# The low half of an LSTM state as a two-column scan, with the output gate's tanh written twice

### Which function is being tuned?

```python
def step(carry, xp):
    h, c = carry
    gates = xp + h @ W_hh.T
    i, f, g, o = jnp.split(gates, 4, axis=-1)
    c = jax.nn.sigmoid(f) * c + jax.nn.sigmoid(i) * jnp.tanh(g)
    h = jax.nn.sigmoid(o) * jnp.tanh(c)
    return ((h, c), h)
```

### What does the change do?

The low part is computed by one tensor_tensor_scan over two columns. Its state starts at 1.0; at each column it is multiplied by data0 and data1 is subtracted. The first column has data0 = tanh_o and data1 = -1, which gives 1 + tanh_o; the second has data0 = tanh_c and data1 = the high part, which gives the low part. data0 must hold both tanhs side by side, so ScalarE computes the output gate's tanh twice: into SBUF as before, and into a PSUM bank beside tanh_c. The instruction that wrote o_twice is gone. c_twice has a PSUM bank of its own; the bank that held the transposed rows is given up, and the transposes go into the output gate's bank of the tile to come. h_parts has four columns for each slot (-1, high, first scan output, low).

```diff
@@ -350,6 +350,7 @@
+    HIGH, LOW = 1, 3
@@ -357,12 +358,12 @@
         tanh_o = ph.sb("tanh_o", [P, 1])
-        o_twice = ph.sb("o_twice", [P, 1])
         terms = ph.sb("terms", [P, 2])
-        cell = ph.ps("cell", [P, 2])
-        c_twice, tanh_c = cell[:, 0:1], cell[:, 1:2]
+        c_twice = ph.ps("c_twice", [P, 1])
+        both_tanh = ph.ps("both_tanh", [P, 2])
+        tanh_o_beside, tanh_c = both_tanh[:, 0:1], both_tanh[:, 1:2]
-        h_parts = ph.sb("h_parts", [P, NH, 2], F16)
+        h_parts = ph.sb("h_parts", [P, NH, 4], F16)
...
-        tp = ph.ps("tp", [P, P])
...
@@ tensor, in beside(v) @@
-                    nc.tensor.transpose(tp[:, :], row[:, :], T.ident[:, :]).then_inc(transposed, 1)
+                    if t >= 2:
+                        pe.wait_ge(tanh_o_beside_ready, (t - 1) * P)
+                    nc.tensor.transpose(gate_o[t % 2][:, :], row[:, :], T.ident[:, :]).then_inc(transposed, 1)
...
                         if t >= 2:
-                            pe.wait_ge(tanh_o_ready, (t - 1) * P)
+                            pe.wait_ge(tanh_o_beside_ready, (t - 1) * P)
@@ scalar, in step(n) @@
                 nc.scalar.activation(tanh_o[:, :], gate_o[t % 2][:, i:i + 1], ACT.Tanh,
                                      scale=unscale).then_inc(tanh_o_ready, 1)
+                nc.scalar.activation(tanh_o_beside, gate_o[t % 2][:, i:i + 1], ACT.Tanh,
+                                     scale=unscale).then_inc(tanh_o_beside_ready, 1)
                 act.wait_ge(c_ready, n + 1)
-                nc.scalar.activation(tanh_c, c_twice, ACT.Tanh, scale=0.5).then_inc(tanh_c_ready, 1)
+                nc.scalar.activation(tanh_c, c_twice[:, :], ACT.Tanh, scale=0.5).then_inc(tanh_c_ready, 1)
@@ scalar, in beside(v) @@
-                    nc.scalar.copy(T.xn_t[:, t * P:(t + 1) * P], tp[:, :]).then_inc(xt_ready, 1)
+                    nc.scalar.copy(T.xn_t[:, t * P:(t + 1) * P], gate_o[t % 2][:, :]).then_inc(xt_ready, 1)
@@ vector, before the steps @@
+            nc.vector.memset(h_parts[:, :, 0:1], -1.0).then_inc(minus_one_ready, 1)
...
+            dve.wait_ge(minus_one_ready, 1)
@@ vector, in step(n) @@
                 nc.vector.scalar_tensor_tensor(out=terms[:, :], in0=tanhs[:, 0:2], scalar=1.0, in1=tanhs[:, 2:4],
-                                               op0=ALU.add, op1=ALU.mult, accum_out=c_twice).then_inc(c_ready, 1)
+                                               op0=ALU.add, op1=ALU.mult, accum_out=c_twice[:, :]).then_inc(c_ready, 1)
+
+                dve.wait_ge(tanh_c_ready, n + 1)
                 dve.wait_ge(tanh_o_ready, n + 1)
-                nc.vector.tensor_scalar(o_twice[:, :], tanh_o[:, :], 1.0, None, ALU.add).then_inc(o_twice_ready, 1)
-
-                dve.wait_ge(tanh_c_ready, n + 1)
-                nc.vector.scalar_tensor_tensor(out=h_parts[:, n % NH, 0:1], in0=tanh_o[:, :], scalar=1.0,
+                nc.vector.scalar_tensor_tensor(out=h_parts[:, n % NH, HIGH:HIGH + 1], in0=tanh_o[:, :], scalar=1.0,
                                                in1=tanh_c, op0=ALU.add, op1=ALU.mult).then_inc(high_ready, 1)
                 nc.vector.scalar_tensor_tensor(out=T.hid_t[:, n:n + 1], in0=tanh_o[:, :], scalar=1.0,
                                                in1=tanh_c, op0=ALU.add, op1=ALU.mult).then_inc(full_ready, 1)
                 dve.wait_ge(high_ready, n + 2)
-                dve.wait_ge(o_twice_ready, n + 1)
-                nc.vector.scalar_tensor_tensor(out=h_parts[:, n % NH, 1:2], in0=tanh_c, scalar=o_twice[:, :],
-                                               in1=h_parts[:, n % NH, 0:1], op0=ALU.mult,
-                                               op1=ALU.subtract).then_inc(low_ready, 1)
+                dve.wait_ge(tanh_o_beside_ready, n + 1)
+                nc.vector.tensor_tensor_scan(out=h_parts[:, n % NH, 2:4], data0=both_tanh[:, :], data1=h_parts[:, n % NH, 0:2],
+                                             initial=1.0, op0=ALU.mult, op1=ALU.subtract).then_inc(low_ready, 1)
```

More of the change, by code:

```diff
@@ L375, in lstm @@
         high_ready, low_ready, full_ready = ph.sem("high_ready"), ph.sem("low_ready"), ph.sem("full_ready")
-        o_twice_ready = ph.sem("o_twice_ready")
+        minus_one_ready, tanh_o_beside_ready = ph.sem("minus_one_ready"), ph.sem("tanh_o_beside_ready")
         ring = ph.sb("ring", [P, NRING, G])
@@ L439, in step @@
                     for g in range(3):
-                        part(w, g, 0)
-                part(0, 3, 0)
+                        part(w, g, HIGH)
+                part(0, 3, HIGH)
                 pe.wait_ge(low_ready, n + 1)
[L443 to L447, removed]
+                part(0, 0, LOW)
+                part(0, 1, LOW)
+                part(0, 2, LOW).then_inc(gates_ready, 1)
+                part(1, 3, HIGH)
+                part(0, 3, LOW).then_inc(gate_o_ready, 1)
             def beside(v):
@@ L565, in _ @@
             s.done(nc.vector.tensor_tensor(wrec[:, 1, :, :], wtmp[:, :, :], wrec[:, 0, :, :], ALU.subtract))
-            nc.vector.memset(cell[:, :], 0.0).then_inc(weights_ready, 1)
+            nc.vector.memset(c_twice[:, :], 0.0).then_inc(weights_ready, 1)
             nc.vector.memset(tanhs[:, 3:4], 0.0).then_inc(c_kept, 1)
-            nc.vector.memset(h_parts[:, NH - 1, 0:1], 0.0).then_inc(high_ready, 1)
-            nc.vector.memset(h_parts[:, NH - 1, 1:2], 0.0).then_inc(low_ready, 1)
+            nc.vector.memset(h_parts[:, :, 0:1], -1.0).then_inc(minus_one_ready, 1)
+            nc.vector.memset(h_parts[:, NH - 1, HIGH:HIGH + 1], 0.0).then_inc(high_ready, 1)
+            nc.vector.memset(h_parts[:, NH - 1, LOW:LOW + 1], 0.0).then_inc(low_ready, 1)
+            dve.wait_ge(minus_one_ready, 1)
             def step(n):
@@ L584, in step @@
                 dve.wait_ge(high_ready, n + 2)
-                dve.wait_ge(o_twice_ready, n + 1)
-                nc.vector.scalar_tensor_tensor(out=h_parts[:, n % NH, 1:2], in0=tanh_c, scalar=o_twice[:, :],
-                                               in1=h_parts[:, n % NH, 0:1], op0=ALU.mult,
-                                               op1=ALU.subtract).then_inc(low_ready, 1)
+                dve.wait_ge(tanh_o_beside_ready, n + 1)
+                nc.vector.tensor_tensor_scan(out=h_parts[:, n % NH, 2:4], data0=both_tanh[:, :], data1=h_parts[:, n % NH, 0:2],
+                                             initial=1.0, op0=ALU.mult, op1=ALU.subtract).then_inc(low_ready, 1)
                 dve.wait_ge(c_ready, n + 1)
-                nc.vector.tensor_scalar(tanhs[:, 3:4], c_twice, 0.5, None, ALU.mult).then_inc(c_kept, 1)
+                nc.vector.tensor_scalar(tanhs[:, 3:4], c_twice[:, :], 0.5, None, ALU.mult).then_inc(c_kept, 1)
             def beside(v):
```

### What does the profiler show before the change?

One profiled execution on the slowest core, in us unless ns is written; L12 is line 12 of the kernel. 1 busy time (PEld: TensorE's weight loads), 2 busy tenths in 40 slices (PEclk: granted clock), 3 DMA queues, 4 the chain that ended last, 5 costly groups with the idle time before them and its releaser, 6 DMA issues. The chain is left out here.

```text
span 8074.4 us, 184517 instructions
## 1 busy us (share of the span) xinstructions
PE 4990.3 (62%) x58912; PEld 3301.7 (41%) x58912; DVE 5857.0 (73%) x34889; ACT 2974.3 (37%) x14890; POOL 312.4 (4%) x566
## 2 busy tenths in 40 slices
PE   4555555555555555555555555555477799899799
PEld 3444444444444444444444444444334222444344
DVE  7777777777777777777777777776566779677644
ACT  3333333333333333333333333333200500677333
POOL 0000000000000000000000000000000700000011
PEclk6555555555555555555555555555588889999899
DMA  1000000000000000000000000000055000000000
GB/s 43 13 14 14 13 13 13 13 14 13 13 14 14 13 13 13 13 14 13 14 13 14 13 13 13 13 14 2 2 172 172 16 0 0 2 1 0 23 4 5
DMA packets 87484, 160.01 MB, mean 20 GB/s; under 512 B 7415, under 2 KB 17567, under 8 KB 86561
## 3 DMA queue, kind: packets, MB, share of 16 engines
q1 hardware_dynamic: 86561, 148.83, 5.9%
HBM read 146.71 MB, written 2.10 MB: 18 GB/s over the span
## 5 line engine op out<-in xcount | busy, mean ns | idle before, releaser
L434 PE MATMUL lstm_gates<-lstm_h_parts,lstm_wrec 128*128 128x1 f16 x36864 | 2021.0, 169 | 2706.0 <-DVE lstm_h_parts L580 2700.6
L434 PEld LDWEIGHTS lstm_gates<-lstm_h_parts,lstm_wrec 128*128 128x128 f16 x36864 | 1608.2, 106 | 3308.2 <-DVE lstm_h_parts L580 3300.1
L490 ACT ACTIVATE lstm_tanhs<-lstm_gates 128x3 f32<-128x3 f32 x4096 | 708.6, 173 | 2669.3 <-PE lstm_gates L434 2669.2
L434 PE MATMUL lstm_gate_o<-lstm_h_parts,lstm_wrec 128*128 128x1 f16 x12288 | 1460.5, 165 | 0.0
L574 DVE SCALAR_TENSOR_TENSOR lstm_terms<-lstm_tanhs 128x2 f32<-128x2 f32 x4096 | 655.2, 160 | 784.7 <-ACT lstm_tanhs L490 559.0
L600 DVE RECIPROCAL lstm_rec<-lstm_dist 128x52 f32<-128x52 f32 (+1 forms) x2560 | 1171.4, 462 | 1.1
L580 DVE SCALAR_TENSOR_TENSOR lstm_h_parts<-lstm_tanh_o,lstm_cell 128x1 f16<-128x1 f32 x4096 | 646.9, 158 | 669.7 <-ACT lstm_cell L496 669.7
L496 ACT ACTIVATE lstm_cell<-lstm_cell 128x1 f32<-128x1 f32 x4096 | 639.0, 156 | 945.3 <-DVE lstm_terms L574 945.3
L434 PEld LDWEIGHTS lstm_gate_o<-lstm_h_parts,lstm_wrec 128*128 128x128 f16 x12288 | 960.9, 104 | 0.0
L586 DVE SCALAR_TENSOR_TENSOR lstm_h_parts<-lstm_cell,lstm_o_twice,lstm_h_parts 128x1 f16<-128x1 f32 x4096 | 905.5, 221 | 7.4 <-DVE lstm_h_parts L580 7.4
L577 DVE TENSOR_SCALAR lstm_o_twice<-lstm_tanh_o 128x1 f32<-128x1 f32 x4096 | 815.1, 199 | 0.0
(11 more groups left out here) (254 smaller groups left out, 5863.1 us busy)
## 6 DMA issues: line engine op xcount, KB each, us to landing
lstm_ring<-in_adj SPq DMA_DIRECT2D x256, 256.0 KB, 2.7
gnn_ring<-in_adj SPq DMA_DIRECT2D x64, 1024.0 KB, 5.3
w<-in_w SPq DMA_DIRECT2D x2, 1364.0 KB, 8.0
heads_cos<-in_cos SPq DMA_DIRECT2D x32, 64.0 KB, 2.1
heads_sin<-in_sin SPq DMA_DIRECT2D x32, 64.0 KB, 2.0
out<-x SPq DMA_DIRECT2D x8, 256.0 KB, 2.3
w<-in_w SPq DMA_DIRECT2D x2, 512.0 KB
heads_wqk<-in_wqk SPq DMA_DIRECT2D x1, 768.0 KB, 4.3
```

The lines of the kernel that those rows point to most:

```text
L434: return nc.tensor.matmul(o, wrec[:, w, g, :], h_parts[:, (n - 1) % NH, k:k + 1], start=False, stop=True, skip_group_check=True)
L490: nc.scalar.activation(tanhs[:, 0:3], gates[t % 2][:, i, :], ACT.Tanh, scale=unscale).then_inc(tanhs_ready, 1)
```

### What were the times without the change?

| | before |
|---|---|
| timed runs, median | 8077.52 us |
| profiled execution, its time | 8076.15 us |
| profiled execution, its span | 8074.4 us |
| VectorE (DVE) busy | 5857.0 us (73%) |
| TensorE matmul (PE) busy | 4990.3 us (62%) |
| ScalarE (ACT) busy | 2974.3 us (37%) |
| TensorE's granted clock, from 300 to 5300 us | 0.50 |
| start of one three-gate tanh (L490) to the next | 1.41 us (2001.41 to 2002.82) |
| idle of PE before the gates' matmuls, put down to the high part (L580) | 2700.6 us |
| a low-part instruction (L586), 4096 times | mean 221 ns |
| an o_twice instruction (L577), 4096 times | mean 199 ns |

### What did the forecast say?

The prediction took the recurrence as the bound: 4096 serial steps of 1.40 us, each a chain through three engines. Shortening each by 0.06 us gains 246 us, giving 7832 us, range 7795 to 7960.

### Did it help?

Change in run time: -2.7%.

The changed kernel takes 0.9726 of the time before, 95% interval 0.9713 to 0.9738. The launches of before lie near 8077 us and those of the changed kernel at 7847 to 7874 us; 0.0274 x 8077 is 221 us, or 2.7%, gained. I had predicted 7832 us (246 us gained), within 7795 to 7960.

A forecast was written before the change was run, and what follows sets the result against it.

The forecast's parts named there:

- The length of a two-column scan: Low part on VectorE: 0.157 us fixed plus two cycles a column gives 0.16 us, 0.06 us under the old 0.22.
- The feared fixed cost of a short scan: Low-part scan: feedback or 16-bit and PSUM operands make it 0.28 us, steps 0.06 us longer, 8323 us; chance of slower 0.09.
- the start delayed behind the write of the full state: Low-part scan: it must first let hid_t's write drain, 0.03 us, giving about 7955 us; no separate chance given.
- TensorE waits 0.07 us a step for the low part: Before the three low weight loads: the most a quicker low part can bring, 287 us in all.
- 0.01 us of it would stay: TensorE's wait for the low part after the change: about 0.01 us, the chain shortening by 0.06 us.
- What was called free: Off the step's chain: o_twice removed, second tanh of o within ScalarE's 0.23 us wait for c; second wait costs nothing.
- the second wait ahead of the high part: Before the high part on VectorE: should cost nothing, as L574 has two and starts 0.03 us behind its tanh.
- The sum: Whole recurrence: 4096 steps, each 0.06 us shorter, 246 us gained.

### Why was the prediction right?

**The main cause.** The low part of h lies on the chain of every step, and its instruction fell from 221 to 160 ns, because it no longer reads a column as its scalar operand. Of the 4096 steps each became 0.0590 us shorter: 241.7 us from the first to the last. With that operand alone changed to a constant in the old kernel (which leaves the factor 1 + tanh_o out of the low part), the steps took 5499.9 us (5741.7 before, 5500.0 in the changed kernel) and the whole 7838.3 us. With the scan of the changed kernel replaced by a multiply-add that again reads a column as its scalar, they took 5742.1 us and the whole 8091.7 us.

**The length of a two-column scan.** The prediction took 0.157 us fixed plus two cycles a column from one 512-column scan of 1.224 us, giving 0.16 us. It measured 160 ns. The working behind it has a slip: the prediction named a slope of 1.02 ns a column, but took off 1.067 us, which is 1024 cycles of 1.042 ns. With the 1.02 it named, 1.224 - 1.044 leaves 0.180 us, two columns take 0.184, and the gain would be 0.037 us a step, some 150 us in all. The unexplained 1.042 was the better value, and no row shown before the result gave it: a two-column scan of 160 ns and the 512-column one of 1224 ns give (1224 - 160) / 510 = 2.09 ns a column, twice 1.043, against (743 - 221) / 511 = 1.02 ns for the multiply-add (743 ns over 512 columns, 221 over one). The Trainium skill says in "DVE: opcode table, instruction layouts, handler registers and perf-mode slots", section "Datapath and trigger behaviour", that the built-in scan runs at half throughput because its feedback costs bubble cycles for each element; the two slopes agree. With two columns that half rate costs only some 2 ns, while the operand saved is worth 60. The feared fixed cost of a short scan (0.28 us) and the start delayed behind the write of the full state do not appear: the scan takes 0.16 us and starts 0.19 us after the high part, as the old instruction did.

**How much of it TensorE can use.** The prediction said that TensorE waits 0.07 us a step for the low part, 287 us in all, and that 0.01 us of it would stay. In the changed kernel with the gates' low matmuls fed from an older low part, so that they never wait (the right low part is left out there), the steps took 5461.4 us: 0.0684 us a step under the old kernel and 0.0094 us under the changed one. Both numbers hold.

**What was called free.** It was free in the recurrence. The second tanh takes 0.18 us and ends before c is known, with 0.17 us of idle time left on ScalarE; o_twice ended before tanh(c) came; the second wait ahead of the high part cost nothing, since that still starts 0.03 us behind the end of tanh(c). The changed kernel without its scan, with all this in it, had steps of the old length (5742.1 us, 5741.7 before).

**What was off.** The sum was 246 us and 221 us were measured. About 4 us are rounding (0.0590 us a step, not 0.06). Most of the rest was no term of the sum: in the traces, 15.7 us more between the last step and the end, 12.1 us of them in the stage of the row maxima (wide matmuls and reductions long after the recurrence), 465.8 us instead of 453.7, where TensorE's granted clock averages 0.85 instead of 0.88. The spans of the two profiled launches differ by 226.9 us; the other 6 us lie between the profiled launch of the changed kernel (7849 us) and most of its others (7851 to 7857), and no trace shows where.

Of the four programs compared there two have the longer row maxima, the changed one and the one with its scan replaced; the old one and the old one with a constant operand do not. So the quicker steps are not what brings it: the old kernel with the constant has them and takes 453.8 us there, and ends at 7838 us where the changed kernel ends at 7849. Which of the other edits shifts it (ScalarE's 4096 extra instructions, VectorE's fewer ones, the banks, or TensorE's waits before the transposes) was not tried and stays open.

### What carries over to other kernels?

In a serial chain of tiny instructions the kind of operand can count for more than the amount of work (here 60 ns for the column against 2 ns for one more column of a scan): look for a scalar read from memory where a constant, a second input or an extra column could carry it, and price the replacement by taking the per-column slope out of a long instance of the same operation. Price the ceiling too, from the distance between the moment when the waiting engine could have gone on and its actual start, since anything quicker than that is lost: here 0.0684 us a step were to be had, and the change took 0.0590. When steps shrink by the predicted amount and the total does not, compare the untouched stages one by one, with their granted clock.

### What did the runs show of the hardware?

**A column as scalar operand costs a one-column multiply-add on VectorE 60 ns.** It took 221 ns with the column and 161 ns with a constant, in the same place of the same kernel. The 512-column scans of the stage behind the recurrence differ by as much: below, in the list by tile of the changed kernel, the start value is a column in seven and a constant in the first. No edit changed that operand there, so that it is the cause in the scans is argued from these rows alone:

```profile
L755 DVE TENSOR_TENSOR_SCAN sums_inc<-sums_w,sums_inc,sums_zero x7: 1284/1285/1285, 5623.4 to 5640.4; 128x512 f32<-128x512 f32 x7
L755 DVE TENSOR_TENSOR_SCAN sums_inc<-sums_w,sums_zero x1: 1225/1225/1225, 5620.6 to 5620.6; 128x512 f32<-128x512 f32 x1
```

**The granted clock can fall behind an idle gap in one program and hold in another.** In the row maxima TensorE runs at full clock (0.39 us a matmul) and then idles 1.06 us, in both kernels after the same 184 matmuls of that stage's tile. First the kernel before, then the changed one (timeline, matmuls only):

```profile
6498.14 0.39 PE L1019 MATMUL maxima_sc<-ka,qa 128*128 128x512 bf16 x1 [1.06 <-DVE maxima_part L1045]
...
6500.29 0.38 PE L1019 MATMUL maxima_sc<-ka,qa 128*128 128x512 bf16 x1
6500.60 0.39 PE L1021 MATMUL maxima_sc<-kb,qb 64*128 64x512 bf16 x1
6500.92 0.39 PE L1019 MATMUL maxima_sc<-ka,qa 128*128 128x512 bf16 x1
```

```profile
6258.50 0.39 PE L1023 MATMUL maxima_sc<-ka,qa 128*128 128x512 bf16 x1 [1.06 <-DVE maxima_part L1049]
...
6260.65 0.50 PE L1023 MATMUL maxima_sc<-ka,qa 128*128 128x512 bf16 x1
6261.07 0.60 PE L1025 MATMUL maxima_sc<-kb,qb 64*128 64x512 bf16 x1
6261.61 0.61 PE L1023 MATMUL maxima_sc<-ka,qa 128*128 128x512 bf16 x1
```

Two microseconds after the gap the matmuls of the changed kernel take 0.61 us, at the granted clock 0.50 (1.2 GHz), and those of before still 0.39 us at 1.00 (2.4 GHz). In the profiled launches the kernel before falls back to 0.50 once in this stage (from near 6542 to 6580 us), the changed one twice (from near 6261 to 6288 and from near 6312 to 6353 us); the old kernel with the constant operand falls back once, the changed one with its scan replaced twice. What decides it was not found. There is one such profile of each program, but the launch times agree with it: the four of the old kernel with the constant took 7835.5 to 7838.5 us, the ten counted ones of the changed kernel 7847.3 us or more, with steps of the same length.
